# Local attention: the mask is added by VectorE between PSUM and SBUF, not by a matmul

### What is the reference?

```python
sim = jnp.einsum('bhwie,bhwje->bhwij', bq, bk2) * QK_SCALE
sim = jnp.where(mask, -jnp.finfo(sim.dtype).max, sim)
attn = jax.nn.softmax(sim, -1)
out = jnp.einsum('bhwij,bhwje->bhwie', attn, bv2)
```

### What does the change do?

The mask matmul and its identity go. VectorE adds the bf16 mask to the scores while it copies them from PSUM to a double buffer in SBUF; the maximum and the exponentials then read that buffer. The next scores wait for the maxima of the item before, not for its exponentials.

```diff
@@ TensorE, scores(n) @@
                 if n:
-                    e.wait_ge(s_exp, n)
-                e.matmul(PS[:, B_SCORE, 0:4 * DH], IDB[:, :], MSKB[:, j, :], start=True, stop=False,
-                         skip_group_check=True)
+                    e.wait_ge(s_nb, n)
                 for u in range(4):
                     for c, r, q in HEADS:
                         a = j * HALF + u * WIN
                         i = e.matmul(PS[q, B_SCORE, u * DH:(u + 1) * DH],
                                      qk[r, p, c * HALF + u * WIN:c * HALF + (u + 1) * WIN],
-                                     lk[r, 2 * g + c, a:a + 2 * WIN],
-                                     start=False, stop=(u == 3), skip_group_check=True)
+                                     lk[r, 2 * g + c, a:a + 2 * WIN], start=True, stop=True)
@@ ScalarE, exps(n, h) @@
-                    x = e.activation(pe_[:, p, u * DH:(u + 1) * DH], PS[:, B_SCORE, u * DH:(u + 1) * DH],
+                    x = e.activation(pe_[:, p, u * DH:(u + 1) * DH], masked[:, p, u * DH:(u + 1) * DH],
@@ VectorE, maxima(n) @@
                 e.wait_ge(s_sc, n + 1)
+                if n >= 2:
+                    e.wait_ge(s_exp, n - 1)
+                e.tensor_tensor(masked[:, p, :], PS[:, B_SCORE, 0:4 * DH], MSKB[:, j, :], ALU.add).then_inc(s_msk, 1)
+                e.wait_ge(s_msk, n + 1)
                 top = PS[:, B_SCORE, 4 * DH:4 * DH + 4]
-                e.tensor_reduce(top, PS[:, B_SCORE, 0:4 * DH].rearrange("p (u k) -> p u k", u=4),
+                e.tensor_reduce(top, masked[:, p, :].rearrange("p (u k) -> p u k", u=4),
                                 AX.X, ALU.max).then_inc(s_mx, 1)
```

More of the change, by code:

```diff
@@ L94, in build @@
         MAT = sb("MAT", [P, 5, P])
-        IDB = sb("IDB", [P, P], BF16)
         CT = sb("CT", [P, 2])
@@ L141, in build @@
         s1 = share(0, 2, 1024)
+        masked = s1[:, :, 0:4 * DH]
         pe_ = share(2048, 2, 1024)
@@ L197, in build @@
         s_mx = sem("s_mx")
+        s_msk = sem("s_msk")
         s_nb = sem("s_nb")
@@ L796, in maxima @@
             def maxima(n):
+                l, j, g = place(n)
                 p = n % 2
                 e.wait_ge(s_sc, n + 1)
+                if n >= 2:
+                    e.wait_ge(s_exp, n - 1)
+                e.tensor_tensor(masked[:, p, :], PS[:, B_SCORE, 0:4 * DH], MSKB[:, j, :], ALU.add).then_inc(s_msk, 1)
+                e.wait_ge(s_msk, n + 1)
                 top = PS[:, B_SCORE, 4 * DH:4 * DH + 4]
-                e.tensor_reduce(top, PS[:, B_SCORE, 0:4 * DH].rearrange("p (u k) -> p u k", u=4),
+                e.tensor_reduce(top, masked[:, p, :].rearrange("p (u k) -> p u k", u=4),
                                 AX.X, ALU.max).then_inc(s_mx, 1)
@@ L1587, in _ @@
             chain(e.memset(MSKB[:, 0, 0:WIN], MASKED))
-            e.tensor_copy(IDB[:, :], IDN)
             e.wait_ge(s_m, 4)
```

### What did one profiled run look like?

The page is one execution under the profiler, slowest core; times in us unless marked ns, Lnnn a source line. Parts: engine busy times, 40 slices in busy tenths (PEclk is TensorE's granted clock), DMA queues, the critical chain, the costliest instruction groups (busy, mean ns, idle before and its releaser), DMA issues. The chain is left out here.

```text
span 462.6 us, 18460 instructions; the slowest of 8 cores (454.7 to 462.6 us)
## 1 busy us (share of the span) xinstructions
PE 399.3 (86%) x7636; PEld 324.1 (70%) x7636; DVE 328.9 (71%) x867; ACT 315.5 (68%) x959; POOL 220.8 (48%) x235
## 2 busy tenths in 40 slices
PE   7889887899998989898989898989897886786886
PEld 6677656677776868676868686868686775564675
DVE  2689986567674676667676767766676849999396
ACT  2388632678886688878888888887888854564250
POOL 4053342676573648484848484846462102443010
PEclk9999998899996999999999999999999999999999
DMA  6991006000051002400140024000000000000000
GB/s 162 319 311 62 0 1 183 3 5 3 3 183 51 3 3 79 155 4 4 55 179 4 3 73 161 4 3 5 4 3 3 3 0 2 0 1 1 1 1 13
DMA packets 10479, 23.72 MB, mean 51 GB/s; under 512 B 1086, under 2 KB 8476, under 8 KB 9628
## 3 DMA queue, kind: packets, MB, share of 16 engines
q1 hardware_dynamic: 10396, 22.54, 15.5%
HBM read 22.40 MB, written 0.13 MB: 49 GB/s over the span
## 5 line engine op out<-in xcount | busy, mean ns | idle before, releaser
L678 ACT ACTIVATE SH<-PS,nb,rq 128x64 f32<-128x64 f32 x192 | 75.1, 396 | 18.6 <-DVE nb L804 18.4
L936 POOL TENSOR_TENSOR qk<-t,rt 128x512 f32<-128x512 f32 x48 | 61.1, 1273 | 36.5 <-DVE t L778 34.9
L927 POOL TENSOR_TENSOR rt<-rt,LT 128x512 f32<-128x512 f32 x48 | 61.0, 1272 | 28.7 <-DVE rt L768 28.5
L458 PE MATMUL PS<-XS,WL 128*128 128x128 f32 x384 | 57.0, 294 | 3.8 <-issue 2.0
L458 PEld LDWEIGHTS PS<-XS,WL 128*128 128x128 f32 x384 | 49.0, 200 | 10.8 <-issue 8.0
L944 POOL TENSOR_TENSOR SH<-SH,rs 128x256 f32<-128x256 f32 x48 | 29.4, 612 | 54.0 <-DVE rs L813 54.0
L1013 PE MATMUL PS<-kT,qz 128*128 128x256 f32 x128 | 32.6, 391 | 12.9 <-DVE SH L1168 7.1
L789 DVE TENSOR_SCALAR rq<-rn 128x4 f32<-128x4 f32 x48 | 11.2, 234 | 39.3 <-ACT rn L666 39.3
L490 PE MATMUL PS<-sq,MAT 128*128 128x256 f32 x96 | 32.0, 416 | 6.6 <-ACT sq L644 6.0
L678 ACT ACTIVATION_READ_ACCUMULATOR SH<-PS,nb,rq 128x1 f32 x192 | 37.3, 194 | 0.0
L644 ACT ACTIVATE sq<-PS 128x512 f32<-128x512 f32 x48 | 28.6, 595 | 11.0 <-DVE rt L768 10.5
(11 more groups left out here) (192 smaller groups left out, 964.4 us busy)
## 6 DMA issues: line engine op xcount, KB each, us to landing
WL<-in_wl SPq DMA_DIRECT2D x6, 2048.0 KB, 9.9
WB<-in_w SPq DMA_DIRECT2D x8, 512.0 KB, 8.4
W<-in_f SPq DMA_DIRECT2D x6, 341.0 KB
WM<-in_wmod SPq DMA_DIRECT2D x2, 384.0 KB, 7.0
W<-in_f SPq DMA_DIRECT2D x6, 128.0 KB
TAB<-in_tabs SPq DMA_DIRECT2D x1, 512.0 KB, 7.1
WG<-in_wgu SPq DMA_DIRECT2D x2, 128.0 KB, 5.4
W<-in_f SPq DMA_DIRECT2D x6, 42.5 KB
```

Of the source, the lines that this page charges most:

```text
L458: m = e.matmul(PS[:, n % 2, i * HALF:(i + 1) * HALF], WL[:, l % 2, w:w + P], x, start=True, stop=True)
L678: x = e.activation(pe_[:, p, u * DH:(u + 1) * DH], PS[:, B_SCORE, u * DH:(u + 1) * DH], ACT.Exp, bias=nb[:, p, u:u + 1], scale=rq[:, n % 4 ...
L927: e.tensor_tensor(x, x, table, ALU.mult).then_inc(s_t2, 1)
L936: e.tensor_tensor(qk[:, p, :], t1[:, p, :], rt[:, p, :], ALU.add).then_inc(s_add, 1)
```

### What were the times without the change?

| | |
|---|---|
| time, median of 3 runs | 464.25 us (460.36 to 498.72) |
| profiled execution | 464.41 us |
| its span on the slowest core (core 1) | 462.6 us; cores 454.7 to 462.6 |
| mean granted clock of TensorE, by core | 0.978 to 0.996 of full speed |
| busy in the span | TensorE 86%, VectorE 71%, ScalarE 68%, GpSimd 48% |

### Did it help?

Slower: a run takes 1.5% more time than it did.

The changed kernel takes 468.56 us (median of 4 runs, 467.02 to 470.20); the kernel before takes 462.39 us (median of 4 runs). The ratio is 1.0147, 95% interval 1.0091 to 1.0204, over runs in the chip's fast state alone, which leaves out one of the kernel before (498.72 us). The change makes the kernel about 1.5% slower, which is clear of noise and not clearly more or less than 2%. The profiled execution took 468.12 us, 466.3 us on its slowest core (core 2); the one before took 464.41 us, so the two traces differ by less than the medians do. The loss lies in the local stage: from the first to the last of its 48 bias instructions (nb) the median of the eight cores is 267.1 us before and 271.5 us after, 4.4 us more; the median span of a core rises from 456.6 to 460.9 us, by about the same.

What follows compares the result with a forecast made beforehand. The prediction priced the add against the slack in the loop maximum, exponentials, reciprocal, shuffle, next maximum. A mean of +0.08 us for 36 items and zero for 12 gave +3 us, so 467 us, range 457 to 479 us.

Steps and rivals of the forecast that it cites:

- +3 us: Local attention stage: whole predicted loss, a mean of +0.08 us counted for 36 items and zero for 12.
- VectorE's new link: Mask add on 256 PSUM columns ahead of the maximum: 0.43 us plus 0.04 us hand-over, 0.47 us.
- Two neighbouring items: VectorE's waits for scores, 0.54 and 0.24 us, as loop slack: one item 0.07 us shorter, the next 0.23 us longer.
- TensorE gets 0.21 us per item back: Score matmuls start 0.21 us after the mask matmul: 10 us over 48 items if nothing else ends last.
- The forecast's first sight: Local attention stage: TensorE busy 255.1 of 280 us, so its matmuls seemed to set the pace.
- +0.08 us for 36 items: Mean of the two neighbouring items' changes, counted where the maximum hardly meets the feed-forward.
- the 12 whose scores run just ahead of the feed-forward: Remaining items of the local stage, counted as zero change because other waits end last there.
- An exponential lasts as long as before: ScalarE's exponentials in the local stage: duration counted as unchanged.
- Rival: a maximum that reads SBUF is held up while GpSimd works: VectorE's reduction delayed: one of two cases for ending slower most strongly; slower by over 2% had chance 0.28 overall.
- The earlier release of the score bank is worth nothing: Score bank in PSUM, local stage: its earlier release was counted as nothing.

### Why was the prediction right, and what of it was too small?

The main cause of the 1.5%: the add put 0.47 us into a loop of ScalarE and VectorE (maximum, exponentials, reciprocal, shuffle, next maximum) that had less slack than that in some of the items. The number that shows it: with the row sums of the exponentials left out, 0.37 us per item on ScalarE, the changed kernel falls from 468.6 to 460.4 us, while the same cut in the kernel before brings 1 to 2 us, from 462 to 460.2. In the traces, the path that ended last runs through the add and the exponentials once in each half of a layer (13 of 48 items) after the change and in 2 items before; it goes on over the reciprocal, the shuffle and the square to TensorE's norms, and not to what stands behind the add in VectorE's list.

Forecast were 467 us and no change within 2%, from a measured 464.25 us; it became 468.6 against 462.4 us. Direction and mechanism were right, and the size, +3 us, was half of the +6 us measured. That 467 came within 2 us of 468.6 is in part luck: the median of 464.25 us that it started from lies 2 us above the 462.4 us measured since. Point by point:

- *VectorE's new link is 0.47 us per item.* It was, nearly: 418 ns for the add, 0.04 us to the maximum. Put into the kernel before by itself, beside the mask matmul, it made the time 1.0164 of before, 7.6 us; two thirds of its 22.6 us went into slack, as the forecast supposed.
- *Two neighbouring items: 0.07 us shorter where VectorE had waited 0.54 us, 0.23 us longer where it had waited 0.24 us.* The median spacings moved by 0.00 (4.77 to 4.77) and by +0.11 us (4.48 to 4.59). The first does not move in any of the seven kernels whose spacings were read, so something other than the mask sets it. With the mask matmul kept, the second grew by 0.28 us: the missing matmul did give something back.
- *TensorE gets 0.21 us per item back, as far as nothing else ends last.* Without any mask work the kernel took 459.7 us, 0.9947 of the time before: 2.5 us less, of 10. Ahead of its norms, which need ScalarE's squares, and of the feed-forward's gate TensorE's saved time turned into longer waits (medians of the eight cores: 3.5 to 7.9 us, 11.6 to 13.9 us). The forecast's first sight, TensorE busy in 255 of 280 us, was worth little as a price. The Trainium skill says under "Perfetto Trace Analysis", section "Identifying the Most-Contended Engine", that matmul busy time is not a good measure of how close TensorE is to its ceiling. No run here measures that ceiling; what the runs show is that busy time was a poor price as well: of 13.4 us of busy matmul taken away (48 x 0.28), 2.5 us came back.
- *+0.08 us for 36 items, and nothing for the 12 whose scores run just ahead of the feed-forward.* This is the term that was mis-sized. The two items that the forecast read are the first and the second of a half; the 12 counted at nothing are the third, and there VectorE had not waited for the scores at all (medians by position 0.65, 0.24, 0.00 and 0.63 us), so there was no slack to use. The third spacing grew most, by 0.39 us (6.58 to 6.97), and the fourth shrank by 0.19 (7.07 to 6.88): the two that hold the feed-forward moved by +0.20 together instead of +0.08. What makes the third grow is only in part known: with the add written back to PSUM it was 6.66 us beside the mask matmul and 6.70 without it, so most of the growth needs the scores in SBUF, by their longer exponentials or by the earlier release of the score bank; no run separates these.
- *An exponential lasts as long as before.* It did not: 396 ns from PSUM, 429 ns from SBUF, four in each turn of the loop. With the add written back to PSUM and the exponentials reading there, the kernel took 1.0105 of the time before instead of 1.0147. The difference, about 2 us, is most of what the forecast lacks, but the intervals overlap (1.0074 to 1.0136, 1.0091 to 1.0204), and that run also had the scores wait for the exponentials again, so it is not shown. The Trainium skill gives, under "Perfetto Trace Analysis", section "Optimizing Scalar/DVE Operations", an access overhead for ScalarE of about 93 ns on SBUF and 51 on PSUM, as time that the engine is busy, 42 ns apart. The 33 ns measured here, between the durations of the profile's rows, agree in direction and roughly in size.
- *Rival: a maximum that reads SBUF is held up while GpSimd works.* It was not: 428 ns, and 427 to 430 on every core.
- *The earlier release of the score bank is worth nothing.* TensorE's wait for the exponentials ahead of the scores was 1.3 us in all before, and it is gone; no run isolates what that is worth.

Of the parts, two were run by themselves: -2.5 us without the matmul, +7.6 us for the add, +5.1 us together. Both at once, with the add in PSUM, were +4.9 us. The ratio of the whole change, 1.0147, stands for 6.8 us; the 2 us between are a difference and not a run of their own.

### What carries over to other kernels?

When work moves from a busy engine to a less busy one, price it against the loop that the receiving engine stands in: its slack is the wait just ahead of the new instruction, item by item and not as a mean. Before counting the saving, look at what the relieved engine waits for next in each position; here three quarters of it became longer waits. A cheap test for a loop is to cut time out of it on a third engine: if the changed kernel then gets faster by far more than the kernel before does (here 8 us against 1 to 2), the loop sets the pace in the changed one.

### What did the runs show of the hardware?

- The reading side of ScalarE matters at this size: 128x64 exponentials take 395 to 397 ns from PSUM and 429 ns from SBUF. For VectorE it did not here: a maximum over 128x256 takes 431 ns from PSUM and 428 ns from SBUF (both write PSUM), an add of scores in PSUM and mask 418 ns into SBUF and 430 ns into PSUM.
- The accumulator read behind an exponential has a row of 187 to 195 ns, but costs only about 0.1 us: two exponentials with it take 0.95 us, without it 0.77 us.
